# Graph stage: adjacency transposed by DMA from fp16 rows instead of by TensorE, with the sums of alternate chunks in alternate PSUM banks

### Which function is being tuned?

```
h = x @ W_sa                                   # x: normalised rows
scores = (h @ a_left)[:, None] + (h @ a_right)[None, :]
e = where(adj != 0, exp(-leaky_relu(scores, 0.01)), 0)
x_a = (e / (e.sum(1) + 1e-5)) @ h
x_b = adj @ (x @ W_gcnb) + b_gcnb
attn_a = sigmoid(concat([adj @ x, x]) @ Wa.T + ba)    # attn_b the same with Wb
x = x + sigmoid(attn_a * x_a + attn_b * x_b)
```

### What does the change do?

Adjacency rows are loaded by GpSimd's DMA queue, which casts float32 to fp16 on the way, after GpSimd's four `inv_std`. SyncE waits for each chunk and issues two DMA transposes from SBUF to SBUF; the twelve small loads stay behind those of the second chunk. The transposes and `keep_adj` leave TensorE and ScalarE, the mask and two of five matmuls read the transposed fp16 in SBUF, and the sums of chunk c lie in banks 4·(c mod 2) to 4·(c mod 2)+3.

```diff
+        adj_rows = R1[:, 0:8192].bitcast(F16).rearrange("p (b i n) -> p b i n", b=4, i=PAIR)
+        adjT = R1[:, 8192:16384].bitcast(F16).rearrange("p (b i t n) -> p b i t n", b=4, i=PAIR, t=T)
...
+        def h_sum(c, i):
+            return B[4 * (c % 2) + i]
+        def g_sum(c, i):
+            return B[4 * (c % 2) + 2 + i]
...
                 for c in range(CH):
                     if c >= 4:
-                        sp.wait_ge(adjT_done, (c - 3) * JP)
-                    sp.dma_start(adj_rows[:, c % 4],
-                                 adj.rearrange("(c i p) n -> c p i n", i=PAIR, p=P)[c]).then_inc(adj_in[c % 4], 16)
+                        sp.wait_ge(gnn_mm, (c - 3) * JP)
+                    sp.wait_ge(adj_in[c % 4], 16 * (c // 4 + 1))
+                    for i in range(PAIR):
+                        sp.dma_start_transpose(adjT[:, c % 4, i], adj_rows[:, c % 4, i]).then_inc(adj_turned[c % 4], 16)
                     if c == 1:
                         for i, b in enumerate((b_gcnb, bv, bo, ln2_g, ln2_b)):
...
-                sp.wait_ge(adjT_done, CH * JP)
+                sp.wait_ge(gnn_mm, CH * JP)
...
+            def load_adj(c):
+                if c >= 4:
+                    pool.wait_ge(adj_turned[c % 4], 32 * (c // 4))
+                nc.gpsimd.dma_start(adj_rows[:, c % 4],
+                                    adj.rearrange("(c i p) n -> c p i n", i=PAIR, p=P)[c]).then_inc(adj_in[c % 4], 16)
             for i in range(4):
                 inv_std(4 * i, 4 * i + 4)
+            for c in range(4):
+                load_adj(c)
...
             for c in range(CH):
+                if c + 4 < CH:
+                    load_adj(c + 4)
                 add_bias(c)
...
-            for n in range(3):
-                turn_adj(n // JP, n % JP)
             for c in range(CH):
+                if c > 1:
+                    pe.wait_ge(gnn_read_act, (c - 1) * PAIR)
+                    pe.wait_ge(gnn_read_dve, (c - 1) * PAIR)
+                pe.wait_ge(adj_turned[c % 4], 32 * (c // 4 + 1))
                 for jp in range(JP):
                     n = c * JP + jp
-                    if n + 3 < CH * JP:
-                        turn_adj((n + 3) // JP, (n + 3) % JP)
-                    if jp == 0 and c > 0:
-                        pe.wait_ge(gnn_read_act, c * PAIR)
-                        pe.wait_ge(gnn_read_dve, c * PAIR)
-                    pe.wait_ge(adjT_kept, n + 1)
                     pe.wait_ge(e_hi, n + 1)
                     pe.wait_ge(e_lo, n + 1)
...
-                            mm(B[6 + i][:, 0:GW], Ab[:, n % 3, a:a + P], G[:, 0, jt, :], start=(jt == 0), stop=False)
+                            at = adjT[:, c % 4, i, jt, :]
+                            mm(g_sum(c, i)[:, 0:GW], at, G[:, 0, jt, :], start=(jt == 0), stop=False)
...
-            def keep_adj(n):
-                act.wait_ge(adjT_done, n + 1)
-                if n >= 3:
-                    act.wait_ge(gnn_mm, n - 2)
-                A(Ab[:, n % 3, :], adjT[n % 4], ACT.Copy).then_inc(adjT_kept, 1)
...
             def mask(n):
-                dve.wait_ge(adjT_kept, n + 1)
+                if jp == 0:
+                    dve.wait_ge(adj_turned[c % 4], 32 * (c // 4 + 1))
...
-                                           in1=adjT[n % 4][:, j * PAIR * P:(j + 1) * PAIR * P],
+                                           in1=adjT[:, c % 4, :, jt, :],
                                            op0=ALU.min, op1=ALU.mult).then_inc(e_masked, 1)
...
             def norm_z1(c0, c1):
                 dve.wait_ge(rstd_made, 4 + 2 * c1)
-                dve.wait_ge(adjT_done, 6 * JP)
+                for b in (2, 3):
+                    dve.wait_ge(adj_turned[b], 64)
```

More of the change, by code:

```diff
@@ L14 @@
 F16 = mybir.dt.float16
-BF16 = mybir.dt.bfloat16
 U32 = mybir.dt.uint32
@@ L60, in gnn_moe_kernel @@
         zT = T3[:, :].bitcast(F16).rearrange("p (s k n) -> p s k n", s=2, k=KT)
-        adj_rows = R1[:, :].rearrange("p (b i n) -> p b i n", b=4, i=PAIR)
-        adj_top = R1[:, :].bitcast(BF16).rearrange("p (b i n s) -> p b i n s", b=4, i=PAIR, s=2)[:, :, :, :, 1]
+        adj_rows = R1[:, 0:8192].bitcast(F16).rearrange("p (b i n) -> p b i n", b=4, i=PAIR)
+        adjT = R1[:, 8192:16384].bitcast(F16).rearrange("p (b i t n) -> p b i t n", b=4, i=PAIR, t=T)
         stacks = R1[:, :].bitcast(F16).rearrange("p (s h n) -> p s h n", s=2, h=HEADS)
@@ L115, in gnn_moe_kernel @@
         ident16 = sb("ident16", [P, P], F16)
-        ident_b = identf[:, :].bitcast(BF16).rearrange("p (n s) -> p n s", s=2)[:, :, 1]
         tri16 = sb("tri16", [P, P], F16)
@@ L135, in gnn_moe_kernel @@
         E16 = scratch[:, 2048:3584].bitcast(F16).rearrange("p (b s n) -> p b s n", b=3, s=2)
-        Ab = scratch[:, 3584:4352].bitcast(F16).rearrange("p (b n) -> p b n", b=3)
         gv = scratch[:, 4352:5888].rearrange("p (i s n) -> p i s n", i=PAIR, s=3)
@@ L174, in gnn_moe_kernel @@
         B = [wide[i // 2][:, i % 2 * BANK:(i % 2 + 1) * BANK] for i in range(4)]
-        adjT = [B[i][:, 0:BANK // 2].bitcast(BF16) for i in range(4)]
         B += [ctx.enter_context(nc.psum_tensor(f"B{i}", [P, BANK], F32))[:, :] for i in range(4, 8)]
@@ L199, in gnn_moe_kernel @@
         sl_kept = sem("sl_kept")
-        adjT_done = sem("adjT_done")
-        adjT_kept = sem("adjT_kept")
+        adj_turned = [sem(f"adj_turned{i}") for i in range(4)]
         caps_made = sem("caps_made")
@@ L701, in _ @@
                 ins.then_inc(sl_done, 1)
[L704 to L715, removed]
             pe.wait_ge(proj_dve, T)
@@ L736, in _ @@
                             a = (j * PAIR + i) * P
-                            mm(B[6 + i][:, 0:GW], Ab[:, n % 3, a:a + P], G[:, 0, jt, :], start=(jt == 0), stop=False)
-                            mm(B[6 + i][:, 0:GW], Ab[:, n % 3, a:a + P], G[:, 1, jt, :], start=False, stop=(jt == T - 1))
+                            at = adjT[:, c % 4, i, jt, :]
+                            mm(g_sum(c, i)[:, 0:GW], at, G[:, 0, jt, :], start=(jt == 0), stop=False)
+                            mm(g_sum(c, i)[:, 0:GW], at, G[:, 1, jt, :], start=False, stop=(jt == T - 1))
                             for k, (r, q) in enumerate(((0, 0), (0, 1), (1, 0))):
-                                ins = mm(B[4 + i][:, 0:D + 1], E16[:, n % 3, r, a:a + P], H[:, q, jt, 0:D + 1],
+                                ins = mm(h_sum(c, i)[:, 0:D + 1], E16[:, n % 3, r, a:a + P], H[:, q, jt, 0:D + 1],
                                          start=(jt == 0 and k == 0), stop=(jt == T - 1 and k == 2))
@@ L1038, in read_sums @@
                 for i in range(PAIR):
-                    A(xa[:, i, 0:D + 1], B[4 + i][:, 0:D + 1], ACT.Copy).then_inc(gnn_read_act, 1)
+                    A(xa[:, i, 0:D + 1], h_sum(c, i)[:, 0:D + 1], ACT.Copy).then_inc(gnn_read_act, 1)
             def tanh_gates(c):
@@ L1079, in _ @@
                     read_sums(n // JP - 1)
-                if n + 2 < CH * JP:
-                    keep_adj(n + 2)
                 if 0 <= n + 1 < CH * JP:
@@ L1324, in mask @@
             def mask(n):
-                jp = n % JP
+                c, jp = n // JP, n % JP
                 dve.wait_ge(e_made, 2 * (n + 1))
-                dve.wait_ge(adjT_kept, n + 1)
+                if jp == 0:
+                    dve.wait_ge(adj_turned[c % 4], 32 * (c // 4 + 1))
                 for j in range(2):
                     jt = 2 * jp + j
-                    part = W[:, n % 4, j * PAIR * P:(j + 1) * PAIR * P]
+                    part = W[:, n % 4, j * PAIR * P:(j + 1) * PAIR * P].rearrange("p (i n) -> p i n", i=PAIR)
                     v.scalar_tensor_tensor(out=part, in0=part, scalar=cap_j[:, jt:jt + 1],
-                                           in1=adjT[n % 4][:, j * PAIR * P:(j + 1) * PAIR * P],
+                                           in1=adjT[:, c % 4, :, jt, :],
                                            op0=ALU.min, op1=ALU.mult).then_inc(e_masked, 1)
@@ L1344, in read_sums @@
                 for i in range(PAIR):
-                    v.tensor_copy(xb[:, i, :], B[6 + i][:, 0:GW]).then_inc(gnn_read_dve, 1)
+                    v.tensor_copy(xb[:, i, :], g_sum(c, i)[:, 0:GW]).then_inc(gnn_read_dve, 1)
             def gate(c):
```

### What did one profiled run look like?

How to read it: one execution, slowest core, us unless ns; L and a number is a source line. 1 busy time by engine, 2 the same in 40 slices (tenths; PEclk the granted TensorE clock), 3 DMA queues, 4 the chain that set the end, 5 groups by cost and what they waited for, 6 DMA issues and landing times.

```text
span 978.3 us, 15224 instructions
## 1 busy us (share of the span) xinstructions
PE 868.6 (89%) x5624; PEld 412.3 (42%) x5624; DVE 696.5 (71%) x1259; ACT 605.7 (62%) x1106; POOL 483.1 (49%) x259
## 2 busy tenths in 40 slices
PE   2989999998897999999999999999698729899995
PEld 1858888886442222222222222222343325455552
DVE  6747888898588677778778778777644455566662
ACT  2467888885335767676767777676444406677671
POOL 1001222222233797979697988979556047122112
PEclk9999999999987999999999999999978958999998
DMA  8803348000505000000002000000000215854400
GB/s 296 238 5 133 124 143 221 1 2 9 122 1 129 1 1 1 1 1 1 1 1 86 1 1 1 1 1 1 1 0 30 101 56 180 305 188 147 140 27 33
DMA packets 53052, 66.83 MB, mean 68 GB/s; under 512 B 17548, under 2 KB 45671, under 8 KB 50932
## 3 DMA queue, kind: packets, MB, share of 16 engines
q1 hardware_dynamic: 50036, 60.10, 19.8%
q0 software_dynamic: 2944, 5.77, 1.6%
HBM read 44.94 MB, written 16.39 MB: 63 GB/s over the span
## 4 chain that ended last, share of the span: by engine, by line
PE 67%; DVE 10%; ACT 7%; issue 7%; POOL 5%; DMA 2%; SPq 1%; POOLq 0%; DVEq 0%; ACTq 0%
PE B L817 12%; PE B L826 11%; PE wide L801 6%; PE B L999 6%; PE B L740 6%; PE wide L985 5%; PE B L832 5%; ACT R L1192 4%; POOL scratch L590 3%; PE B L762 2%; PE B L737 2%; PE B L738 2%; DVE scratch L1331 2%; PE B L770 1%; DVE mx L1446 1%
## 5 line engine op out<-in xcount | busy, mean ns | idle before, releaser
L1192 ACT ACTIVATE R<-B 128x512 f32<-128x512 f32 x512 | 286.1, 595 | 151.5 <-PE B L817 130.9
L1446 DVE TENSOR_REDUCE mx<-wide 128x2 f32<-128x1024 f32 x256 | 300.8, 1221 | 81.0 <-PE wide L801 80.4
L590 POOL TENSOR_TENSOR scratch<-scratch,R 128x2048 f32<-128x2048 f32 x63 | 285.5, 4532 | 37.8 <-ACT R L1192 34.5
L817 PE MATMUL B<-R 97*128 97x512 f16 x512 | 183.5, 394 | 17.3 <-ACT R L1192 13.1
L826 PE MATMUL B<-R 128*32 128x512 f32 x1024 | 139.4, 615 | 0.3 <-ACT T L1158 0.3
L817 PEld LDWEIGHTS B<-R 97*128 97x128 f16 x512 | 42.9, 97 | 222.3 <-ACT R L1192 184.4
L740 PE MATMUL B<-R,scratch 128*128 128x257 f16 x768 | 127.3, 275 | 0.0
L639 POOL DMA_INDIRECT out_dram<-R x32 | 30.6, 957 | 111.9 <-DVE R L1603 104.5
L737 PE MATMUL B<-R,scratch 128*128 128x258 f16 x256 | 70.2, 274 | 14.3 <-DVE scratch L1339 9.6
L536 POOL TENSOR_TENSOR rstd<-veps,half 128x2 f32<-128x2 f32 (+1 forms) x24 | 24.8, 1034 | 113.5 <-DVE veps L1253 113.5
L740 PEld LDWEIGHTS B<-R,scratch 128*128 128x128 f16 x768 | 75.2, 98 | 10.2
(11 more groups left out here) (165 smaller groups left out, 1170.3 us busy)
## 6 DMA issues: line engine op xcount, KB each, us to landing
R<-in_adj_dram SPq DMA_DIRECT2D x8, 2048.0 KB, 9.0
R<-in_L_ffn_w_dram SPq DMA_DIRECT2D x16, 1024.0 KB, 7.2
moe_x<-blank SPq DMA_DIRECT2D x1, 3212.5 KB
moe_in<-blank SPq DMA_DIRECT2D x1, 3200.0 KB
R<-moe_x SPq DMA_DIRECT2D x8, 385.5 KB
R<-scratch SPq DMA_DIRECT2D x24, 128.0 KB, 2.4
T<-moe_in SPq DMA_DIRECT2D x8, 384.0 KB
XI<-in_x_dram SPq DMA_DIRECT2D x4, 512.0 KB, 5.4
```

What stands on the lines that cost most here:

```text
L590: nc.gpsimd.tensor_tensor(p_sum, PT[:, SUM_KT[0] % PTK, :] if i == 1 else p_sum, PT[:, SUM_KT[i] % PTK, :], ALU.add).then_inc(p_summed, 1)
L817: mm(B[4 + m % 2], k_stack[0:HROWS + 1, 4 * g + h, kt * P:(kt + 1) * P], q_stack[0:HROWS + 1, 4 * g + h, c * QC:(c + 1) * QC], start=True, ...
L1192: A(PT[:, kt % PTK, h * QC:(h + 1) * QC], B[4 + m % 2], ACT.Exp, scale=SCALE).then_inc(p_made, 1)
L1446: v.tensor_reduce(mx[:, :, :].rearrange("p (r j q) a -> p r q a j", r=2, j=2)[:, i // 16, i // 4 % 4, i % 4, :], wide[k % 2][:, :].rearran ...
```

### How long did it take before?

| What | us |
|---|---|
| median of 3 runs | 980.12 |
| the profiled execution: time, span | 980.06, 978.3 |
| busy over the span: TensorE matmul, VectorE, ScalarE, GpSimd | 868.6, 696.5, 605.7, 483.1 |
| graph stage: ScalarE's last copy of the left scores, first mask | 55.10, 58.06 |
| VectorE's second read of sums, in chunks 0 and 1 | 81.89, 103.08 |
| the same in chunks 2, 3 and 4 | 124.27, 145.45, 166.64 |
| last matmuls of the stage | 230.90 |
| busy in 90 to 110 us: TensorE matmul, VectorE, ScalarE | 18.83, 17.13, 16.52 |
| the four transposes of a step (busy time) | 0.39 to 0.40 |

### What happened to the run time?

Run time went up by 2.6%.

The changed kernel takes 1005.38 us, the median of 4 runs (1000.28 to 1006.37); before, on the same chip, 979.82 us (977.41 to 981.47). The ratio is 1.0263, with a 95% interval of 1.0205 to 1.0321: slower by some 26 us, where 977 us was forecast. The profiled execution took 1000.28 us and is the fastest of the four; its span is 998.5 us against 978.3. Two more executions of the changed kernel are on record outside this median, 1001.47 and 1013.43 us.

What follows compares the result with a forecast made beforehand. The prediction took a loop between VectorE and ScalarE to bound the graph stage, TensorE close behind. Gains of some 7 us less charges of 4 gave 977 us, range 969 to 985.

Steps and rivals of the forecast that it cites:

- a loop of VectorE and ScalarE binds the stage, with TensorE only just behind: Graph stage: mask, fp16 rounding and next exponentials follow one another, 2.37 us a step; a chunk takes 21.19 us.
- The gain of 0.4 us in a steady chunk: Steady chunks of the graph stage: transposes, adjacency copy and TensorE's wait for the sums leave, 2.8 us for seven chunks.
- Chunk 0 as TensorE's: First chunk of the graph stage: no gates, so TensorE bounds it; 8 x 0.24, 1.9 us gained.
- The earlier first mask: Start of the graph stage: 1.2 us from no wait for transposes and copy, perhaps 1 us from an earlier last weight load.
- I take the mask to cost the same from SBUF: VectorE's mask in the graph stage: reading adjacency from SBUF was taken to add no time.
- The allowance of 1 us: Charge against the gain: 1 us for GpSimd's descriptor work for adjacency loads beside VectorE.
- The charge of 3 us for late small loads: Start: small loads behind the second chunk's transposes issue from 41 to 56 or 57 us; first mask wanted about 56.
- The rival named as strongest: Start: slow or crowding DMA transposes make biases or first transposed chunk 10 us late, giving 983 us; slower had chance 0.28.

### Why was the prediction wrong?

**The main causes of the measured outcome.** The change made the kernel slower, 1005.38 us against 979.82 (ratio 1.0263), for two reasons of like size; at a like granted clock, as worked out at the end of this part, the loss is 16 to 18 us. First, the small loads (biases and norm gains), which VectorE awaits before its first mask, stood behind four DMA transposes whose issue held SyncE's queue from 34.92 to 57.39 us; the last of them landed at 67.96, and the first mask came at 67.99 us instead of 58.06. With those loads alone issued ahead, the first mask came at 56.55 us and the span fell from 998.5 to 986.0. Second, the mask now reads both inputs from SBUF, and VectorE is then held up while GpSimd works. In the changed kernel the longest mask took 1.85 us against a median of 0.48, and a chunk 22.25 to 22.7 us instead of 21.19. With nothing but the mask's adjacency operand moved from PSUM to SBUF, the kernel before took 995.97 us, ratio 1.0120, at 22.40 us a chunk instead of 21.19; with GpSimd's elementwise work cut to one column, the changed kernel's chunks took 20.97 us. With the small loads ahead and GpSimd's work light together, the changed kernel took 980.61 us beside 986.97 of the kernel before, ratio 0.9951 (0.9909 to 0.9993), and its stage ended 4.55 us earlier than before. The light work alone made the stage of the kernel before 1.65 us shorter, so 2.90 us of that are the change's own.

**That a loop of VectorE and ScalarE binds the stage, with TensorE only just behind: right.** The steps kept their 2.37 us (from the first mask after, at 67.99 us, to the next, at 70.36). Taking GpSimd's disturbance out of both kernels leaves 21.08 us a chunk before and 20.97 after.

**The gain of 0.4 us in a steady chunk, from transposes and copies that leave: right in kind, too large.** With GpSimd light in both kernels it is 0.11 us a steady chunk, and 0.6 us over the seven chunks (148.41 against 147.83) in place of 2.8.

**Chunk 0 as TensorE's, 0.24 us gained in each of its eight steps, 1.9 us: near in size by luck.** From the first mask to the first read of the sums the time went from 23.49 to 21.80 us, 1.69. But before, the first two steps took 2.37 us, as the loop does, and five took 2.43 or 2.44; 1.36 us of the gain is one step of 3.73 us, from 62.80 to 66.53. In it ScalarE's copy waited 1.83 us, not for a transpose (those of the first four steps were made together, from 55.95 us) but for its buffer: the matmuls of the first step, which read it, ran from 60.47 to 64.49 us, for the most part at the lower of TensorE's two clock levels, 1.2 GHz. Without the copy that wait is gone (start and end us, length, busy us of TensorE matmul, weight load, VectorE, ScalarE and GpSimd, granted clock, DMA share, GB/s):

```profile
62.80 0.87 DVE L1331 SCALAR_TENSOR_TENSOR scratch<-scratch,cap_j,wide 128x256 f32<-128x256 f32 x2
64.59 0.60 ACT L1065 ACTIVATE scratch<-wide 128x512 f16<-128x512 bf16 x1 [1.83 <-PE B L740]
66.53 0.87 DVE L1331 SCALAR_TENSOR_TENSOR scratch<-scratch,cap_j,wide 128x256 f32<-128x256 f32 x2
```

```profile
62.00:64.00 2.00, 2.00 (x11) 1.42 (x10) 1.56 (x3) 0.76 (x2) 0.00 (x0) 0.50 0.00 0
```

**The earlier first mask, 1.2 us without transposes and copy ahead of it and 1 us from the last weight load: the first right, the second too large.** With the small loads out of the way the first mask came 1.51 us earlier than before. From ScalarE's last copy of the left scores to the first mask it was 1.82 us instead of 2.96, 1.14 less. That last copy came at 54.73 instead of 55.10 us, 0.37 earlier; the weight load itself took 4.27 instead of 4.87 us.

**"I take the mask to cost the same from SBUF": this step failed.** It is true of a mask alone (479 ns against 475) and false beside GpSimd. The price was 8.98 us over seven chunks against the kernel before, net of the small gain; the operand's move alone, in the kernel before, cost 8.53. The sign of it was in the trace before. The fp16 remainder, whose two inputs were both in SBUF, took 1.01 us when GpSimd added to x beside it and 0.69 otherwise:

```profile
91.83 1.01 DVE L1339 SCALAR_TENSOR_TENSOR scratch<-scratch 128x512 f16<-128x512 f32 x1 [0.70 <-ACT scratch L1071]
```

So did a sum of four columns with two SBUF inputs that starts beside GpSimd's bias addition: it took 0.59 us, from 104.19 us, and ended at 104.78, where the addition ended at 104.75; with GpSimd's work light it took 0.16. The mask, one input in PSUM, stayed at 0.86 or 0.87 us a pair throughout.

The allowance of 1 us "for GpSimd's descriptor work beside VectorE" went to the wrong work of GpSimd: with the elementwise work light, chunks with a load took no longer than those without. With the full work, each of the three steady chunks with a load took 0.43 us longer, 1.3 us in all, which is near the 1 us by luck: by the timelines, the issue puts the bias addition off until the masks run. The Trainium skill, in "SBUF — State Buffer", section "SBUF: two separate sides", says that VectorE and GpSimd share a pair of SBUF ports as an exclusive lock, which a VectorE operation with two SBUF inputs takes against a GpSimd operation that reads SBUF, and that the loser waits for the whole instruction. The traces agree on which operations are held up: with two SBUF inputs a pair of masks took 2.23 us beside an addition of 1.19, with one input in PSUM 0.86 us beside the same addition. The small sum that ended 0.03 us after the addition fits a wait for its end. Which of the two comes first is not as clear: the second mask of the 2.23 us pair took 1.85 us though by its record it started some 0.4 us ahead of the addition, and starts on GpSimd are rough.

**The charge of 3 us for late small loads: the mechanism was right, the size was not.** The order of events came as forecast, but the second chunk's transposes were taken as short to issue: the small loads were to follow from 41 us and followed from 57.43. Issuing the four transposes ahead of them took 22.47 us, 13.89 of them for the first, while the other adjacency loads ran. The small loads themselves then took only from 57.43 to 63.42 us to issue, less than the 15.5 assumed. The forecast's terms for the start add up to a first mask at about 59 us (58.06 less 1.2 less 1 plus 3); it came at 67.99, so this term was short by 9 us. The rival named as strongest, "the biases or the first transposed chunk arrive 10 us late", did happen, through the biases and norm gains; its 983 us lacked the price of the mask, which is the other half of the loss.

**The rest of the time, and what stays open.** The landmarks explain 17.2 of the 20.2 us between the two profiled spans. The other 3.0 us lie behind the stage, and the median lies a further 5 us above the profiled run. Both go with the mean granted clock of the execution. The kernel before ran 37 times beside the experiments: the 20 executions at 0.952 to 0.959 took 977.5 to 982.7 us, the 17 at 0.942 to 0.949 took 986.2 to 990.0. Of the changed kernel's four, the one at 0.951 took 1000.28 us and the three at 0.943 or 0.944 took 1005.03 to 1006.37. At a like clock the difference is thus about 18 us (982.3 at 0.952 against 1000.28) or 16 to 17 us (989.3 at 0.944 against the other three), close to the 17.2 of the landmarks. Behind the stage the profiled executions took 747.0 us (before, 0.955), 748.9 (small loads first, 0.956), 750.0 (changed, 0.951) and 754.3 (light GpSimd work, 0.942); 747.0 and 748.9 at nearly one clock show that some 2 us come from elsewhere. What sets an execution's clock, whether it is the cause of the time or goes with it, and whether the change makes the lower values more frequent, stays open: the medians' 26 us are some 8 to 10 us more than the difference at a like clock.

### What carries over to other kernels?

Moving the second input of a VectorE operation from PSUM to SBUF, where the other already is, was free here only while GpSimd was quiet: count the SBUF inputs of each VectorE operation in the binding loop, and look in the trace for operations of VectorE that already come in two durations. Before slow-issuing DMAs (here transposes) are put on a queue, list what stands behind them and which engine waits for it first; moving twelve small loads ahead was worth 11.4 us at the first mask. And work taken off an engine that the loop does not wait for buys next to nothing: 256 transposes and 64 copies gave 0.11 us a chunk where they were not on the path, and 1.7 us in the one chunk where a copy had to wait for TensorE.

### What did the hardware show that was not expected?

DMA transposes of a 128 x 2048 fp16 tile from SBUF to SBUF held the issuing queue for long: 1.58 us at least, 2.16 us in the median and 13.89 us at most, where a plain load took 0.43 to 0.58 us when nothing crowded it. The 13.89 us were measured beside the cast loads, and crowding holds plain loads too: beside the adjacency loads of the kernel before, one small load held the queue for 5.09 us. How much of the 13.89 is the transpose's own is not shown. The line's instructions after, and their time to landing:

```profile
L418 SPq DMA_TRANSPOSE R<-R x16: 1579/2156/13894, 34.9 to 168.2; - x16
...
DMA to landing us min/median/max: 3.8/5.5/18.7
```

With the small loads issued first, eight of them still held it for 39.51 us. The Trainium skill, in "Advanced Engine Details and Errata", section "X-Bar Transpose (TRN2)", calls transposing DMAs as fast as regular ones. The median landing of 5.5 us, beside cast loads, is not far from a plain 512 KB load's 5.1 us here. The time for which the issuing queue is held is another matter: it is several times a plain load's (2.16 us in the median against 0.43 to 0.58).

While the biases were awaited, TensorE stood still and its granted clock fell to the lower of its two levels, 1.2 GHz, at which it began the stage (columns as above):

```profile
58.00:63.00 5.00, 0.00 (x0) 0.00 (x0) 0.00 (x0) 0.00 (x0) 0.00 (x0) 0.70 0.81 112
63.00:68.00 5.00, 0.00 (x0) 0.00 (x0) 0.01 (x1) 0.00 (x0) 0.00 (x0) 0.50 0.84 95
68.00:73.00 5.00, 2.60 (x13) 1.86 (x14) 3.39 (x7) 2.85 (x6) 0.72 (x1) 0.50 1.11 219
```

It cost little that is new: chunk 0 was still shorter than before, where TensorE also spent part of it at the lower level (0.50 from 62 to 64 us, 0.83 on average from 60 to 70) and ScalarE's copy waited for its matmuls.
